# Pixel transfers dealt out to the SyncE and ScalarE queues, and one gate matmul moved, in a vision-transformer layer on eight cores

## The chip, the cores and the metric

The kernel runs on all 8 cores of one Trainium2 chip, each core with its own four images. The metric is device microseconds of the slowest core for one execution. The cores do not talk to each other: a core that is late makes the whole execution late.

## What is computed

A batch of 32 images is cut into 16x16 patches, projected to 192 features, given a class token, and sent through one attention layer and one mixture-of-experts layer.

```python
h = patches @ W_proj.T + b_proj                 # 64 tokens per image, 768 -> 192
h = concatenate([cls_tok, h], axis=1)           # one class token ahead of them
h = h + attn(layernorm(h))                      # 12 heads of 64, causal
x2 = layernorm(h)
scores = sigmoid(x2 @ gate_weight.T)            # 8 experts in 4 groups, top 2 of the top 2 groups
y = sum over experts of cw[:, e] * ((silu(x2 @ w1[e].T) * (x2 @ w3[e].T)) @ w2[e].T)
h = h + y + shared_expert(x2)
```

## The kernel before

Each core has 256 patch tokens, handled as two tiles of 128 (tile 0 and tile 1, two images each), and one class token, which is the same for all images and is computed beside them. Everything is float32, and each engine has its program written out by hand with semaphores between them. No planner or scheduler changes the order: the order in the code of an engine is the order on that engine.

**Loading.** SyncE issues all large loads on its own DMA queue. `pix0` holds, for each of six chunks of 128 pixel features, the projection weights (192 columns) and the pixels of tile 0 (128 columns). It comes in three transfers of two chunks (line 187), called p0, p1 and p2 here. `pix1` holds the pixels of tile 1 in two transfers of three chunks (line 189), called r0 and r1. Then come the two halves of the query and key weights (lines 191 and 193), the value weights (195), the output weights (197), the expert weights (200) and the down projections (201). From the second half of the query and key weights on, each issue waits for one pixel transfer: line 193 for p1, line 195 for p2, line 197 for r0, line 200 for r1. ScalarE issues three small loads on the other queue, at the start of its program: the class token (line 675, four rows), the projection bias into row 0 of `brow` (line 677, one row, after GpSimd has cleared `brow` in line 225), and the output bias (line 678, one row).

**Embedding.** TensorE's program runs matmuls on constants to bridge the wait (`keep_warm`, line 302), then the chunks of p0 (`embed`, line 308), then the bias for both tiles (`embed_bias`, line 318), then the chunks of p1, the turn of the class token (line 544), four more `keep_warm` matmuls, the chunks of p2, and tile 1's chunks of r0 and r1. The layer norm of tile 0 runs on VectorE, GpSimd and ScalarE meanwhile. TensorE then turns tile 0 (`turn_tile`, line 321) and makes its queries and keys (line 338 on), which need the first half of the query and key weights.

**Gate and experts.** After attention, `turn_tile` turns the normalised tokens of each tile, and ScalarE and VectorE copy the turned features to `x2_a` (features 0 to 127) and `x2_d` (features 128 to 191, kept twice, in rows 0 to 63 and 64 to 127). The gate logits of three groups (tile 0, tile 1, class token) go to one bank, by `gate_a` (line 480) for the first 128 features and `gate_d` (line 485) for the other 64. `gate_done` is raised by `gate_d(1)`. ScalarE then takes the exponential (line 715), loads the table of Silu (line 717), and VectorE runs the 16 steps of `route`, with `product(0)` put in after step 8 and `product(1)` after step 15 (line 857 is the product). The hidden layer is made by `hidden_a` (line 503, 128 features) and `hidden_d` (line 513, the other 64) for eight jobs. Job 4's `hidden_a` writes to the bank that `product(0)` reads, so it waits for that product:

```python
if n == 3:
    pe.wait_ge(gate_exp, 1)
elif n >= 4:
    pe.wait_ge(f_prod, n - 3)
```

The down projections (line 526) and the sums on VectorE (line 871) end the kernel, with the class token's expert sum made by GpSimd (lines 283 to 296) and put in by one matmul (line 532).

Of the kernel before, what the change touches and what calls it, by code (L numbers as in the profile page):

```python
# [12 lines left out]
P = 128  # L13
# [7 lines left out]
def vit_tower(nc, first, second, rows, rows_b, w_qk, w_v, w_o, w_ffn, w_2, out):  # L21
# [7 lines left out]
    DR = D - P  # L29
# [3 lines left out]
    NR = NE - 1  # L33
# [13 lines left out]
    with ExitStack() as ctx:  # L47
        def sb(name, shape, dt=F32):
            return ctx.enter_context(nc.sbuf_tensor(name, shape, dt))

        def sem(name):
            return ctx.enter_context(nc.semaphore(name))
# [4 lines left out]
        def bank(n):  # L57
            return pair[n // 2][:, n % 2, :]
# [10 lines left out]
        pix0 = sb("pix0", [P, KC, D + P])  # L69
        pix1 = sb("pix1", [P, KC, P])  # L70
# [8 lines left out]
        gate_w = wqk[:, 1, 3 * HF:3 * HF + 2 * NR].rearrange("p (a e) -> p a e", e=NR)  # L79
        gbias = wqk[:, 1, 3 * HF + 2 * NR:3 * HF + 3 * NR]  # L80
        c_row = sb("c_row", [IMG, D])
        brow = sb("brow", [P, D])
# [15 lines left out]
        x2_a, x2_d = (sb(n, [P, TC]) for n in ("x2_a", "x2_d"))  # L98
# [15 lines left out]
        cxb = sb("cxb", [P, 2, P])  # L114
# [13 lines left out]
        d_pix0 = [sem(f"d_pix0_{n}") for n in range(3)]  # L128
        d_pix1 = [sem(f"d_pix1_{n}") for n in range(2)]
        d_qk = [sem(f"d_qk{n}") for n in range(2)]  # L130
        d_ffn = [sem(f"d_ffn{n}") for n in range(3)]
        d_brow, cst_zero, brow_zero, cst_set, cvrow_kept, cv_turned = (sem(n) for n in (
            "d_brow", "cst_zero", "brow_zero", "cst_set", "cvrow_kept", "cv_turned"))
# [36 lines left out]
        def tile_columns(t):  # L170
            return slice(0, P) if t == 0 else slice(P + 1, TC)
# [11 lines left out]

        @block.sync
        def _(sp):
            for n in range(3):
                sp.dma_start(pix0[:, 2 * n:2 * n + 2, :], first[n]).then_inc(d_pix0[n], 16)
            for n in range(2):
                sp.dma_start(pix1[:, 3 * n:3 * n + 3, :], second[n]).then_inc(d_pix1[n], 16)

            sp.dma_start(wqk[:, 0, :], w_qk[0]).then_inc(d_qk[0], 16)
            sp.wait_ge(d_pix0[1], 16)
            sp.dma_start(wqk[:, 1, :], w_qk[1]).then_inc(d_qk[1], 16)
            sp.wait_ge(d_pix0[2], 16)
            sp.dma_start(wv[:], w_v).then_inc(d_v, 16)
            sp.wait_ge(d_pix1[0], 16)
            sp.dma_start(wo[:], w_o).then_inc(d_o, 16)
            sp.wait_ge(d_pix1[1], 16)
            for n in range(3):
                sp.dma_start(wffn[:, n, :], w_ffn[n]).then_inc(d_ffn[n], 16)  # L200
            sp.dma_start(w2[:], w_2).then_inc(d_w2, 16)

            sp.wait_ge(yc_kept, 1)
            sp.dma_start(out[0:IMG, :], c_out[:]).then_inc(stored, 16)
            sp.wait_ge(y_added, NT * NE - 1)
            sp.dma_start(out[IMG:IMG + P, :], y_out[:, 0, :]).then_inc(stored, 16)
            sp.wait_ge(y_added, NT * NE)
            sp.dma_start(out[IMG + P:IMG + 2 * P, :], y_out[:, 1, :]).then_inc(stored, 16)
            sp.wait_ge(stored, 48)

        @block.gpsimd
        def _(pool):
# [7 lines left out]
            def inverse_deviation(var, done, value):  # L220
                pool.wait_ge(done, value)
                nc.gpsimd.tensor_tensor(var, var, power[0:var.shape[0], :], ALU.pow).then_inc(done, 1)  # L222

            nc.gpsimd.memset(ones[:], 1.0).then_inc(ones_set, 1)
            nc.gpsimd.memset(brow[:], 0.0).then_inc(brow_zero, 1)
            nc.gpsimd.memset(power[:], -0.5)
            nc.gpsimd.memset(cst[:], 0.0).then_inc(cst_zero, 1)
            step(nc.gpsimd.memset(ident[:], 0.0))
# [70 lines left out]
        def _(pe):  # L299
# [176 lines left out]
            def gate_a(g):  # L476
                if g == 2:
                    pe.wait_ge(cxb_done, 1)
                a = x2_a[:, tile_columns(g)] if g < 2 else cxb[:, 0, :]
                pe.matmul(bank(2)[:, g * NR:(g + 1) * NR], a, gate_w[:, 0, :], start=(g == 0), stop=False,  # L480
                          skip_group_check=True)

            def gate_d(g):
                d = x2_d[0:DR, tile_columns(g)] if g < 2 else cxb[0:DR, 1, :]
                mm = pe.matmul(bank(2)[:, g * NR:(g + 1) * NR], d, gate_w[0:DR, 1, :], start=False, stop=True,
                               skip_group_check=True)
                if g == 1:
                    mm.then_inc(gate_done, 1)

            def hidden_a(n):  # L490
                c0, count, x0, width, b = FFN[n]
                if n in (2, 3, 4, 5, 6, 7):
# [5 lines that stand above are left out]
                for i in range(count):  # L498
                    g, e = divmod(c0 + i, EG)
                    pe.wait_ge(d_ffn[g], 16)  # L500
                    for m in range(2):
                        w = (2 * e + m) * P
                        pe.matmul(bank(b + m)[:, i * width:(i + 1) * width], wffn[:, g, w:w + P],  # L503
                                  x2_a[:, x0:x0 + width], start=(i == 0), stop=False, skip_group_check=True)

            def hidden_d(n):
                c0, count, x0, width, b = FFN[n]
                for i in range(count):
                    g, e = divmod(c0 + i, EG)
                    for m in range(2):  # L510
                        rows = slice(m * DR, (m + 1) * DR)
                        w = (2 * EG + e) * P
                        mm = pe.matmul(bank(b + m)[:, i * width:(i + 1) * width], wffn[rows, g, w:w + P],  # L513
                                       x2_d[rows, x0:x0 + width], start=False, stop=True, skip_group_check=True)
                mm.then_inc(f_done, 1)
# [27 lines left out]
            for part in range(2):  # L543
                mm = pe.transpose(bank(7)[:, part * IMG:(part + 1) * IMG], c_xn1[:, part * P:(part + 1) * P],
                                  ident[0:IMG, 0:IMG])
# [45 lines left out]
            turn_tile(1, xn2, xn2_done, 4, x2_turned)  # L591
            pe.wait_ge(x2_dve, 1)
            gate_d(0)
            gate_d(2)
            hidden_d(0)
            pe.wait_ge(x2_act, 2)
            gate_a(1)
            hidden_a(1)
            pe.wait_ge(x2_dve, 2)
            gate_d(1)  # L600
            hidden_d(1)
            for n in (2, 3, 4):
                hidden_a(n)
# [13 lines left out]
        def _(act):  # L617
# [9 lines left out]
            def keep_h0(t):  # L627
                act.wait_ge(ln1[t], 1)
                nc.scalar.copy(h0[:, t, :], bank(t)[:, 0:D]).then_inc(h0_kept, 1)
# [37 lines left out]
            def silu_of(n):  # L667
                _, count, _, width, b = FFN[n]
                act.wait_ge(f_done, n + 1)
                if n >= 3:  # L670
                    act.wait_ge(f_prod, n - 2)
                nc.scalar.activation(silu[:, n % 3, 0:count * width], bank(b)[:, 0:count * width], ACT.Silu  # L672
                                     ).then_inc(f_silu, 1)

            nc.scalar.dma_start(c_row[:], rows).then_inc(d_rows, 16)
            act.wait_ge(brow_zero, 1)
            nc.scalar.dma_start(brow[0:1, :], rows_b[0:1]).then_inc(d_brow, 16)
            nc.scalar.dma_start(bo_row[:], rows_b[1:2]).then_inc(d_bo, 16)
            keep_h0(0)
            keep_x1_a(0)  # L680
# [324 lines left out]
```

## Time and profile before

| | us |
|---|---|
| median of 3 runs | 66.1 |
| lowest and highest of them | 65.44 and 66.12 |
| the profiled execution | 65.45 |
| span of its slowest core (core 1) | 63.7 |
| spans of the eight cores | 62.5 to 63.7 |
| TensorE busy, share of that span | 93% |
| VectorE, GpSimd, ScalarE busy | 54%, 36%, 34% |

The span runs from a core's first to its last instruction; the time of the execution holds what lies around it too (65.45 - 63.7 = 1.75 us here). All rows are of core 1 unless a core is named. Times in rows are microseconds from the span's start. PE is TensorE, PEld its weight loads, DVE VectorE, ACT ScalarE, POOL GpSimd, and SPq and ACTq are the instructions by which SyncE and ScalarE issue transfers. Idle time in square brackets stands ahead of the row, with what ended it.

### The profile page before, as it was taken

To read this page: it belongs to the slowest core of one execution; us is meant where nothing else is said; L and a number is where in the kernel's file an instruction comes from. 1 tells how busy PE (TensorE), PEld (TensorE's weight loads), DVE (VectorE), ACT (ScalarE), POOL (GpSimd) and SP (SyncE) were. 2 spreads that over 40 slices of the span, in tenths; PEclk is the share of its full clock that TensorE was granted. 3 is DMA by queue.
4 is the path that set the end of the run, shared out by engine and by line. 5 is a ranking of instruction groups with operands and counts; after the bars stand their busy time and mean duration, and the time that the engine had idled before them with its cause. 6 is when DMAs were issued, how large, how long until landed. Compare 5 with 4: busy or idle time off the path is not lost.

```text
span 63.7 us, 1488 instructions; the slowest of 8 cores (62.5 to 63.7 us)
## 1 busy us (share of the span) xinstructions
PE 58.9 (93%) x573; PEld 46.5 (73%) x573; DVE 34.6 (54%) x111; ACT 21.3 (34%) x61; POOL 23.2 (36%) x54
## 2 busy tenths in 40 slices
PE   5999999799999999999999798999999999999920
PEld 1359667699879897564698796899867787899900
DVE  0044104854165568589765937310598900999950
ACT  0700002226595495839390401010860702400000
POOL 5437003060001999940003031500001599988200
PEclk9999999999999999999999999999999999999999
DMA  0597999999999852000000000000000000000003
GB/s 0 168 258 196 267 295 285 301 342 321 336 364 305 320 213 80 4 0 5 10 0 0 5 0 0 0 10 0 0 0 0 0 0 0 0 5 0 0 20 106
DMA packets 2187, 6.71 MB, mean 105 GB/s; under 512 B 250, under 2 KB 772, under 8 KB 2180
## 3 DMA queue, kind: packets, MB, share of 16 engines
q1 hardware_dynamic: 2168, 6.61, 33.4%
q8 instruction: 4, 0.07, 0.4%
q14 instruction: 3, 0.02, 0.1%
q10 hardware_dynamic: 12, 0.00, 0.0%
HBM read 6.42 MB, written 0.20 MB: 104 GB/s over the span
## 4 chain that ended last, share of the span: by engine, by line
PE 61%; DMA 13%; DVE 10%; issue 6%; SPq 3%; ACT 2%; DVEq 1%
DMA pix<-second 13%; PE pair L503 11%; PE pair L467 7%; PE pair L355 5%; PE pair L338 5%; PE pair L513 5%; PE pair L366 4%; PE pair L346 4%; DVE y_out L871 4%; PE pair L321 4%; DVE hid L857 3%; PE pair L373 3%; PE pair L450 2%; PE pair L421 2%; PE pair L308 2%
## 5 line engine op out<-in xcount | busy, mean ns | idle before, releaser
L503 PE MATMUL pair<-x_a,wffn 128*128 128x257 f32 (+2 forms) x48 | 9.2, 338 | 0.4 <-ACT x_a L711 0.3
L503 PEld LDWEIGHTS pair<-x_a,wffn 128*128 128x128 f32 x48 | 7.1, 190 | 1.8 <-DVE hid L857 0.8
L526 PE MATMUL pair<-w,hid 128*128 128x192 f32 x36 | 6.3, 329 | 0.0
L222 POOL TENSOR_TENSOR mv<-mv,power 128x1 f32<-128x1 f32 x4 | 2.2, 550 | 10.8 <-DVE mv L747 10.8
L526 PEld LDWEIGHTS pair<-w,hid 128*128 128x128 f32 x36 | 5.8, 190 | 0.3 <-issue 0.3
L302 PE MATMUL pair<-const-bfloat16-1.0 128*128 128x512 bf16 x13 | 5.0, 551 | 0.8 <-PEq L994 0.8
L308 PEld LDWEIGHTS pair<-pix 128*128 128x128 f32 x24 | 4.5, 213 | 1.6 <-DMA pix<-first 1.1
L308 PE MATMUL pair<-pix 128*128 128x192 f32 x24 | 5.3, 363 | 0.1
L513 PE MATMUL pair<-x_d,wffn 64*128 64x257 f32 (+2 forms) x48 | 5.4, 344 | 0.0
L871 DVE SCALAR_TENSOR_TENSOR y_out<-pair,g_w,y_out 128x192 f32<-128x192 f32 x16 | 5.4, 408 | 0.0
L857 DVE TENSOR_TENSOR hid<-pair,silu 128x257 f32<-128x257 f32 (+2 forms) x8 | 3.5, 454 | 3.1 <-ACT silu L672 3.0
L636 ACT ACTIVATE q<-pair,wqk 128x128 f32<-128x128 f32 x12 | 3.5, 365 | 4.6 <-PE pair L357 4.6
L672 ACT ACTIVATE silu<-pair 128x257 f32<-128x257 f32 (+2 forms) x8 | 3.2, 406 | 5.3 <-PE pair L513 5.1
L513 PEld LDWEIGHTS pair<-x_d,wffn 64*128 64x128 f32 x48 | 4.0, 186 | 0.9 <-issue 0.7
L467 PE MATMUL pair<-wo,z 128*128 128x192 f32 x24 | 4.3, 329 | 0.4 <-ACT z L663 0.4
L467 PEld LDWEIGHTS pair<-wo,z 128*128 128x128 f32 x24 | 3.8, 190 | 0.5 <-ACT z L663 0.5
L338 PE MATMUL pair<-x_a,wqk 128*128 128x128 f32 x24 | 3.6, 286 | 0.3 <-ACT x_a L620 0.3
L222 POOL TENSOR_TENSOR c_mv<-c_mv,power 4x1 f32<-4x1 f32 x2 | 1.1, 540 | 7.8 <-DVE c_mv L731 7.8
L355 PE MATMUL pair<-x_d,wqk 64*128 64x128 f32 x24 | 3.7, 289 | 0.0
L357 PE MATMUL pair<-xs_d,wqk 64*128 64x128 f32 x24 | 3.7, 289 | 0.0
L302 PEld LDWEIGHTS pair<-const-bfloat16-1.0 128*128 128x128 bf16 x13 | 1.5, 126 | 3.0 <-issue 2.7
L770 DVE TENSOR_REDUCE smax<-pair 128x6 f32<-128x390 f32 x4 | 2.2, 561 | 2.5 <-PE pair L421 2.5
(140 smaller groups left out, 109.9 us busy)
## 6 DMA issues: line engine op xcount, KB each, us to landing
wffn<-w_ffn SPq DMA_DIRECT2D x3, 576.0 KB, 11.7
wqk<-w_qk SPq DMA_DIRECT2D x2, 588.0 KB, 8.5
pix<-first SPq DMA_DIRECT2D x3, 320.0 KB, 5.3
w<-w SPq DMA_DIRECT2D x1, 864.0 KB, 14.0
wv<-w_v SPq DMA_DIRECT2D x1, 576.0 KB, 8.6
wo<-w_o SPq DMA_DIRECT2D x1, 576.0 KB, 9.6
pix<-second SPq DMA_DIRECT2D x2, 192.0 KB, 7.5
out<-y_out SPq DMA_DIRECT2D x2, 96.0 KB
```

The lines of the kernel that those rows point to most:

```text
L302: pe.matmul(dst[:, 0:columns], warm, nc.const_aps.tensor(1.0, [P, columns], BF16), start=True, stop=True)
L308: mm = pe.matmul(bank(t)[:, 0:D], x, pix0[:, c, 0:D], start=(t == 0 and c == 0), stop=(c == KC - 1))
L338: pe.matmul(bank(b)[:, j * P:(j + 1) * P], wqk[:, half, j * P:(j + 1) * P], x_a[:, t, :], start=(j == 0), stop=False, skip_group_check=True)
L355: pe.matmul(bank(b)[:, j * P:(j + 1) * P], wqk[0:DR, half, c], x_d[:, t, :], start=False, stop=True, skip_group_check=True)
L357: mm = pe.matmul(bank(b + 1)[:, j * P:(j + 1) * P], wqk[DR:P, half, c], xs_d[DR:P, t, :], start=False, stop=True, skip_group_check=True)
L467: mm = pe.matmul(bank(2 + t)[:, 0:D], z[:, j, t, :], wo[:, j, :], start=(j == 0), stop=(j == HP - 1))
L503: pe.matmul(bank(b + m)[:, i * width:(i + 1) * width], wffn[:, g, w:w + P], x2_a[:, x0:x0 + width], start=(i == 0), stop=False, skip_group ...
L513: mm = pe.matmul(bank(b + m)[:, i * width:(i + 1) * width], wffn[rows, g, w:w + P], x2_d[rows, x0:x0 + width], start=False, stop=True, ski ...
L526: mm = pe.matmul(down_bank(c, t)[:, 0:D], hid[:, c, tile_columns(t)], w2[:, c, :], start=True, stop=True)
L636: ins = nc.scalar.activation(q[:, jj, t * P:(t + 1) * P], bank(4 + 2 * (n % 2))[:, j * P:(j + 1) * P], ACT.Identity, bias=bq[:, jj:jj + 1])
L857: nc.vector.tensor_tensor(hid[:, c0:c0 + count, x0:x0 + width], bank(b + 1)[:, 0:count * width].rearrange("p (e c) -> p e c", c=width), si ...
L871: ins = nc.vector.scalar_tensor_tensor(out=y_out[:, t, :], in0=src, scalar=g_w[:, t, c - 1:c], in1=y_out[:, t, :], op0=ALU.mult, op1=ALU.add)
```

## The change

Three edits. The two transfers p1 and r0 move from SyncE's queue to ScalarE's, behind the projection bias and ahead of the output bias; SyncE keeps p0, p2, r1 and all weights, and its waits stay. GpSimd clears `brow` before `ones` instead of after it. `gate_d(1)` stands directly behind `gate_a(1)`, ahead of `hidden_a(1)`, and for that group it multiplies 128 rows instead of 64; rows 64 to 127 of the gate weights are zeros there, and rows 64 to 127 of `x2_d` hold the second copy of the features.

```diff
-            for n in range(3):
+            for n in (0, 2):
                 sp.dma_start(pix0[:, 2 * n:2 * n + 2, :], first[n]).then_inc(d_pix0[n], 16)
-            for n in range(2):
-                sp.dma_start(pix1[:, 3 * n:3 * n + 3, :], second[n]).then_inc(d_pix1[n], 16)
+            sp.dma_start(pix1[:, 3:6, :], second[1]).then_inc(d_pix1[1], 16)
...
+            nc.gpsimd.memset(brow[:], 0.0).then_inc(brow_zero, 1)
             nc.gpsimd.memset(ones[:], 1.0).then_inc(ones_set, 1)
-            nc.gpsimd.memset(brow[:], 0.0).then_inc(brow_zero, 1)
...
-                d = x2_d[0:DR, tile_columns(g)] if g < 2 else cxb[0:DR, 1, :]
-                mm = pe.matmul(bank(2)[:, g * NR:(g + 1) * NR], d, gate_w[0:DR, 1, :], start=False, stop=True,
+                rows = P if g == 1 else DR
+                d = x2_d[0:rows, tile_columns(g)] if g < 2 else cxb[0:rows, 1, :]
+                mm = pe.matmul(bank(2)[:, g * NR:(g + 1) * NR], d, gate_w[0:rows, 1, :], start=False, stop=True,
                                skip_group_check=True)
...
             gate_a(1)
-            hidden_a(1)
             pe.wait_ge(x2_dve, 2)
             gate_d(1)
+            hidden_a(1)
             hidden_d(1)
...
             nc.scalar.dma_start(brow[0:1, :], rows_b[0:1]).then_inc(d_brow, 16)
+            nc.scalar.dma_start(pix0[:, 2:4, :], first[1]).then_inc(d_pix0[1], 16)
+            nc.scalar.dma_start(pix1[:, 0:3, :], second[0]).then_inc(d_pix1[0], 16)
             nc.scalar.dma_start(bo_row[:], rows_b[1:2]).then_inc(d_bo, 16)
```

ScalarE's issues at the start of its program, before; `c_row` is the class token, `brow` the projection bias, `bo_row` the output bias:

```order
L675 DMA c_row<-rows 4x192
L677 DMA brow<-rows_b 1x192 [waits brow_zero]
L678 DMA bo_row<-rows_b 1x192
L629 ACT_TABLE_LOAD
L629 COPY h<-pair 128x192 [waits ln1_0]
```

The same place now:

```order
L676 DMA c_row<-rows 4x192
L678 DMA brow<-rows_b 1x192 [waits brow_zero]
L679 DMA pix<-first 128x640
L680 DMA pix<-second 128x384
L681 DMA bo_row<-rows_b 1x192
L630 ACT_TABLE_LOAD
L630 COPY h<-pair 128x192 [waits ln1_0]
```

p1 and r0 stand third and fourth there, behind the bias row, and the table load comes two issues later.

SyncE's issues at the start of its program, before (`first` is p0 to p2, `second` r0 and r1):

```order
L187 DMA pix<-first 128x640 x3
L189 DMA pix<-second 128x384 x2
L191 DMA wqk<-w_qk 128x1176
L193 DMA wqk<-w_qk 128x1176 [waits d_pix0_1]
L195 DMA wv<-w_v 128x1152 [waits d_pix0_2]
```

The same place now:

```order
L187 DMA pix<-first 128x640 x2
L188 DMA pix<-second 128x384
L190 DMA wqk<-w_qk 128x1176
L192 DMA wqk<-w_qk 128x1176 [waits d_pix0_1]
L194 DMA wv<-w_v 128x1152 [waits d_pix0_2]
```

SyncE's queue now holds p0, p2, r1 and the first weights in this order; the wait for p1 is now a wait for a transfer of the other queue.

TensorE around the gate, before (L480 and L485 are the two parts of the gate, L503 and L513 the two parts of the hidden layer):

```order
L485 MATMUL pair<-wqk,cxb 128x8
L513 MATMUL pair<-x_d,wffn 128x129 x6
L480 MATMUL pair<-wqk,x_a 128x8
L503 MATMUL pair<-x_a,wffn 128x128 x6
L485 MATMUL pair<-wqk,x_d 128x8
L513 MATMUL pair<-x_d,wffn 128x128 x6
L503 MATMUL pair<-x_a,wffn 128x257 x6
```

The same place now (line numbers are one lower or higher):

```order
L486 MATMUL pair<-wqk,cxb 128x8
L514 MATMUL pair<-x_d,wffn 128x129 x6
L479 MATMUL pair<-wqk,x_a 128x8
L486 MATMUL pair<-wqk,x_d 128x8
L504 MATMUL pair<-x_a,wffn 128x128 x6
L514 MATMUL pair<-x_d,wffn 128x128 x6
L504 MATMUL pair<-x_a,wffn 128x257 x6
```

The last gate matmul moved ahead of the six matmuls of tile 1's `hidden_a`.

## Rows read from the trace of the kernel before

**Rows 1.** Spans and granted clock of two cores.

```profile
core 1: 63.7 us, clock 0.999
...
core 4: 62.5 us, clock 1.000
```

**Rows 2.** Chain that ended last: start, duration, what.

```profile
2.58 8.00 DMA pix<-second
...
12.42 0.91 PE pair L338 x6
...
47.55 1.13 PE pair L503 x4
...
50.19 2.80 PE pair L503 x12
```

**Rows 3.** Timeline of the first 13 us: start, duration, engine, line, operation.

```profile
0.73 0.53 ACTq L675 DMA_DIRECT2D c_row<-rows  x1
...
0.74 1.33 SPq L187 DMA_DIRECT2D pix<-first  x3
...
0.88 0.26 POOL L225 MEMSET brow<- 128x192 f32 x1
...
1.30 0.23 ACTq L677 DMA_DIRECT2D brow<-rows_b  x1
...
1.56 0.36 ACTq L678 DMA_DIRECT2D bo_row<-rows_b  x1
...
6.50 0.33 SPq L193 DMA_DIRECT2D wqk<-w_qk  x1
6.53 0.62 PEld L308 LDWEIGHTS pair<-pix 128*128 128x128 f32 x4 [0.31 <-DMA pix<-first]
...
8.59 0.33 SPq L195 DMA_DIRECT2D wv<-w_v  x1
...
9.97 0.32 ACT L629 COPY h<-pair 128x192 f32<-128x192 f32 x1 [6.73 <-DVE stats L741]
```

**Rows 4.** Timeline of core 4, the earliest core, same stretch.

```profile
5.66 0.68 PEld L308 LDWEIGHTS pair<-pix 128*128 128x128 f32 x4
...
7.44 2.68 PEld L308 LDWEIGHTS pair<-pix 128*128 128x128 f32 x16
...
11.21 0.91 PE L338 MATMUL pair<-x_a,wqk 128*128 128x128 f32 x6 [0.19 <-DMA wqk<-w_qk]
```

**Rows 5.** DMA queues, 3.1 to 3.5 us: packets, MB, share; q10 is ScalarE's queue.

```profile
q10 hardware_dynamic: 2, 0.00, 0.7%
```

**Rows 6.** DMA queues, 3.5 to 6 us; q1 is SyncE's queue, no other moved.

```profile
q1 hardware_dynamic: 218, 0.49, 92.8%
```

**Rows 7.** DMA queues, 6 to 6.3 us.

```profile
q1 hardware_dynamic: 47, 0.09, 85.0%
q10 hardware_dynamic: 2, 0.00, 0.9%
```

**Rows 8.** Timeline around the gate, 41 to 48 us.

```profile
41.44 0.29 DVE L815 COPY x_d<-pair 128x128 f32<-128x128 f32 x1 [0.65 <-PE pair L321]
...
42.89 1.58 PE L503 MATMUL pair<-x_a,wffn 128*128 128x128 f32 x12
...
44.63 0.93 PE L513 MATMUL pair<-x_d,wffn 64*128 64x128 f32 x11
44.83 0.19 ACT L715 ACTIVATE g_t<-pair 128x24 f32<-128x24 f32 x1 [3.22 <-PE pair L485]
45.03 1.28 ACT L717 ACT_TABLE_LOAD   x1
...
46.94 0.56 DVE L857 TENSOR_TENSOR hid<-pair,silu 128x387 f32<-128x387 f32 x1
```

**Rows 9.** Timeline of the class token's expert sum, near the end.

```profile
58.70 0.59 POOL L296 TENSOR_TENSOR ysum<-ysum 128x192 f32<-128x192 f32 x1
59.56 0.35 PEld L532 LDWEIGHTS pair<-ysum,ones 128*128 128x128 f32 x2
```

## The prediction, made before the changed kernel ran

> **What bounds the kernel now.** I read the spans of the cores first, then the chain that ended last, then the timeline of the two places that the change touches, then the DMA queues in short stretches. The spans differ by 1.2 us between the first and the last core [rows 1]. The chain says where that comes from [rows 2]: it runs over a pixel transfer for its first 10 us, and from the first query matmul (line 338, at 12.42 us in core 1) on nearly all of it is TensorE. In core 4 that matmul starts at 11.21 [rows 4]. From there to the end core 1 takes 63.7 - 12.42 = 51.28 us and core 4 62.5 - 11.21 = 51.29 us [rows 1, 2, 4]. So the kernel is two parts: a start whose length depends on when transfers land, which differs by core, and a rest of 51.3 us that is the same everywhere. The slowest core's start decides. In the rest, TensorE waits for VectorE in the expert stage: the product of line 857 runs from 46.94 to 47.50, and the chain takes up TensorE's line 503 at 47.55 [rows 2, 8]. The three edits fall on the start (pixels, bias) and on that one wait (gate).
>
> **The bias row's clearing: nothing.** ScalarE issues the class token until 0.73 + 0.53 = 1.26 and the bias row at 1.30; GpSimd had cleared `brow` by 0.88 + 0.26 = 1.14 [rows 3]. The issue waited for ScalarE itself, not for the clearing. Cover: that first issue. If the clearing were the later one it would cost at most 0.26 us of a row that is wanted only after p0.
>
> **The gate: 0.33 us off.** The gate's last matmul now needs VectorE's copy of line 815, which ends at 41.44 + 0.29 = 41.73 [rows 8], while `hidden_a(1)`, ahead of which it now stands, began at 42.89 and ended at 44.47 [rows 8]. So the added wait is empty, and what is queued behind it (`hidden_a(1)`) isn't held. The matmul itself is moved, not added; I take its 128 rows to cost what its 64 rows cost, since both have eight columns. The exponential then starts about 1.55 us earlier than 44.83 (those 1.58 us, less a little), at about 43.3. Behind it on ScalarE come the table load of 1.28 us and the first Silu, both as early, so the first product starts near 45.4 instead of 46.94 [rows 8]. TensorE asks for it after jobs 2 and 3 of `hidden_a`, which start at 44.63 + 0.93 = 45.56 and need two thirds of a block. An undisturbed block of twelve records takes 2.80 us; the block with the wait ran from 45.56 to 47.55 + 1.13 = 48.68, that is 3.12 us [rows 2, 8]. The difference, 0.32 to 0.33 us, is all that the wait costs, and the product now ends at about 45.95, ahead of the request at 45.56 + 1.87 = 47.4. Bounds: 0 if the moved matmul costs TensorE as much as the wait did, 0.5 if the product's whole lateness was on the path; I take the measured 0.33. Next in line is GpSimd's class-token sum, which ends at 58.70 + 0.59 = 59.29, before TensorE's matmul on it at 59.56 [rows 9]. TensorE moves up by 0.33, to 59.23, but the sum starts from the gate's weights, which come about 1.5 us earlier, so it doesn't become the bound.
>
> **The pixels.** An issue costs SyncE 1.33 / 3 = 0.44 us [rows 3]. Two fewer bring its first weight issue forward by 0.9 us, but that weight transfer stands behind the pixels in the same queue and can't move sooner. On ScalarE two issues (0.9 us) delay the first table load; it has nothing else to do until 9.97, after 6.73 idle us [rows 3], so this is hidden.
>
> What counts is the order in which the DMA engines take the two queues. ScalarE's queue already carried two single rows. The bias row was issued at 1.30 and moved with its completion between 3.1 and 3.5; the output bias was issued at 1.56, and from 3.5 to 6 us no packet of that queue moved while SyncE's moved 218; it moved between 6 and 6.3 [rows 3, 5 to 7]. The landing of p1 released SyncE's next issue at 6.50 [rows 3]. So on the engine that carried those rows, one row went after p0 and the next only after p1: a queue gets one transfer per turn, and a waiting transfer waits for the whole transfer of the other queue. Fed into the new order: on most engines p0, then p1 from ScalarE's queue (issued at about 1.57), then p2, r0, r1, which is the order of before. But on the engine that has the bias row, that row takes ScalarE's turn after p0, p2 takes SyncE's, and p1 goes third. A transfer has landed when its last engine is done, so p1 lands when that engine has moved three large transfers instead of two.
>
> Its time, for core 1: not before 7.5 (the second row moved at about 6.1, one more transfer of 0.33 MB at the 0.09 MB per 0.3 us of that moment takes 1.1, and p1's landing came 0.2 to 0.5 after the row) and not after 8.59, when all of p2 had landed [rows 3, 7]. I take 7.65, near the lower end, since one engine is seldom the last of 16. In core 1 TensorE started p1's chunks at 6.53, having waited [rows 3]. How long the rest of the start takes, where no transfer is late, core 4 shows: 11.21 - 5.66 = 5.55 us from p1's chunks to line 338 [rows 4], with p2's chunks 7.44 - 5.66 = 1.78 after p1's, so that p2 at 8.59 is no longer waited for (7.65 + 1.78 = 9.43). That gives 7.65 + 5.55 = 13.20 instead of 12.42: +0.78 us. Bounds: if the pixels land earlier everywhere, core 4 is a floor, since its line 338 waited 0.19 us for the query weights [rows 4], which stand behind the pixels in either order; half of the way from core 1 to it is -0.6; if p1 lands with p2, 8.59 + 5.55 = 14.14, +1.72.
>
> **Sum.** 65.45 - 0.33 + 0.78 = 65.90 us for an execution like the profiled one. That execution was 0.65 under the median of 66.1, so for the median 66.1 + 0.45 = 66.55 us, 0.7% more. A measurement of this kernel tells about 1% (0.66 us) from no change.
>
> **The rivals.**
>
> 1. *The two queues make no difference.* All transfers are issued by 3 us either way and the engines are full from then on, 92.8% of 16 engines between 3.5 and 6 [rows 6]. If p1 keeps its place on every engine, because the bias row and p1 go in one turn, only the gate is left: 66.1 - 0.33 = 65.77. For it: total bytes and engines are the same. Against it: the two single rows went in different turns. The Trainium skill has this as a rule, in "DMA: Bandwidth & Descriptors", section "Issuing engines are not separate DMA queues": all issuing engines share the same DMA engines, and a second one saves only the time of issuing. By that rule this rival would be the result; the trace agrees that issuing is short beside the transfers.
>
> 2. *Slower.* p1 and p2 end together on many engines, because the queues alternate in smaller pieces than transfers, or because p1, issued 0.4 us later than p2, isn't there yet when p0 ends, so that p2 goes first. Place: TensorE's wait ahead of p1's chunks. Price: 14.14 - 12.42 = 1.72, less 0.33: 66.1 + 1.39 = 67.49. It decides from p1 landing after about 8.3 in the slowest core. For it: p0's engines end around 3.1 to 3.5, close to when p1's issue, ended near 2.0, can have reached them. Against it: the long stillness of ScalarE's queue in [rows 6], which small turns would not leave. The skill's page named above, in "Queues, rings and completion order", says that an engine changes rings only at packet boundaries, with some 9 to 17 descriptors in a packet. By that rule a turn is about a transfer's share of one engine, not a row, which the trace bears out.
>
> 3. *Faster.* Two queues keep more requests under way and the early transfers land sooner: the slowest core starts its queries midway between cores 1 and 4, at (12.42 + 11.21) / 2 = 11.8, -0.6. With the gate 66.1 - 0.93 = 65.17. For it: 218 packets in 2.5 us are only 0.49 MB, 196 GB/s, against 0.3 MB per us a moment later [rows 6, 7]. Against it: the engines were busy all that time, so the packets were slow, not missing.
>
> **How the numbers follow.** My forecast 0.40, rival 1 0.28, rival 2 0.16, rival 3 0.16. The forecast's own range is 66.3 to 67.0 (p1 at 7.4 to 8.1). 1% around 66.1 is 65.44 to 66.76. Faster: three quarters of rival 3 (0.12) and a quarter of rival 1 by scatter of the landings (0.07), 0.19. Slower: rival 2 nearly whole (0.15) and a third of the forecast (0.13), 0.28. Within 1%: the remaining 0.53. The range of 8 in 10 leaves out the outer half of rivals 2 and 3 and little of the tails: 65.3 to 67.4.
>
> **What would show it.** In the profile after: TensorE's weight loads of p1's chunks waiting for a pixel transfer in most cores, until 7 to 8 us in the slowest; SyncE's issue of the second query weights, which waits for p1, as late; line 338 at 13 us or more in the slowest core, and some 51.0 us from there to the end instead of 51.3; the exponential of the gate about 1.5 us earlier against line 338, and TensorE's hidden blocks without the idle 0.33. The forecast is wrong if p1's chunks start where they did, if the rest isn't shorter by 0.3, or if the pause ahead of p1 lowers TensorE's granted clock, which stood at 0.999 and 1.000 [rows 1] and for which nothing is set aside.

## The result, and the profile after

The changed kernel takes 69.13 us (median of 4 runs, 68.29 to 69.59), beside 65.91 us for the kernel before on the same chip (4 runs, 65.44 to 66.12): a ratio of 1.039, with a 95% interval of 1.033 to 1.045. The forecast was 66.55 us, with a range up to 67.4. It was wrong: where 0.45 us more was predicted, the change costs 2.6 us by the ratio and 3.2 by the medians. Medians here count every run of a kernel and ratios only runs in which no die was slowed (of the changed kernel 68.78 and 68.29 us), and where fewer than two such runs exist the time is told without a ratio. The profiled execution of the changed kernel took 68.78 us.

Line numbers of the changed kernel differ by one to three from before: `embed` is line 307, the bias 317, `keep_warm` 301, the first query matmul 337, `gate_d` 486, `hidden_a` 504. SyncE's issue that waits for p1 is line 192, for p2 194, for r0 196, for r1 199. In an experiment that adds lines they lie a little further on.

Spans and granted clock of the cores (full is 2.4 GHz):

```profile
core 0: 67.0 us, clock 0.975
...
core 2: 65.4 us, clock 1.000
...
core 7: 66.6 us, clock 0.974
```

Against [rows 1] every core is longer, and two of them also ran for a while at the lower clock. The chain that ended last, now in core 0 (start, duration, what):

```profile
1.59 7.18 DMA pix<-first
...
11.14 4.07 PE pair L307 x16
...
15.77 0.91 PE pair L337 x6
```

In [rows 2] the chain went over r1, the last pixel transfer, and reached the queries at 12.42. Now it goes over p1, from ScalarE's issue at 1.59 to its landing at 8.77, and reaches the queries at 15.77. The timeline of core 0 shows who waits (idle time ahead of a row, and what ended it, in brackets):

```profile
4.33 0.92 PE L307 MATMUL pair<-pix 128*128 128x192 f32 x4
5.09 0.81 PE L317 MATMUL pair<-brow,ones 128*128 128x192 f32 x4
8.79 0.33 SPq L192 DMA_DIRECT2D wqk<-w_qk  x1
8.82 0.92 PE L307 MATMUL pair<-pix 128*128 128x192 f32 x4 [2.92 <-DMA pix<-first]
9.17 0.43 SPq L194 DMA_DIRECT2D wv<-w_v  x1
...
10.93 4.28 PE L307 MATMUL pair<-pix 128*128 128x192 f32 x16
11.81 0.33 SPq L196 DMA_DIRECT2D wo<-w_o  x1
...
15.77 0.91 PE L337 MATMUL pair<-x_a,wqk 128*128 128x128 f32 x6 [0.34 <-ACT x_a L621]
```

TensorE stands 2.92 us ahead of p1's chunks. SyncE's issue of line 194, which needs p2, follows line 192 without a wait of its own, so p2 was in first. It is so in all eight cores: p1 releases line 192 between 6.87 and 8.89 us, where in the kernel before it landed between 4.8 and 6.5. Core 2 has p1 as late as core 0:

```profile
8.92 0.92 PE L307 MATMUL pair<-pix 128*128 128x192 f32 x4 [3.09 <-DMA pix<-first]
...
10.86 3.10 PE L307 MATMUL pair<-pix 128*128 128x192 f32 x16
...
14.52 0.91 PE L337 MATMUL pair<-x_a,wqk 128*128 128x128 f32 x6 [0.31 <-ACT x_a L621]
```

but starts its queries 1.25 us earlier. The sixteen records of the last pixel chunks take 4.28 us in core 0 and 3.10 in core 2 (2.76 where nothing is late). The stretches of core 0 say why; the columns are the stretch, its length, TensorE busy with its records, the granted clock, the DMA share and GB/s:

```profile
5.00:6.00 1.00, 0.90 (x6) 1.00 0.36 28
6.00:8.00 2.00, 0.00 (x0) 1.00 0.94 256
8.00:10.00 2.00, 1.18 (x7) 1.00 0.95 281
10.00:11.00 1.00, 1.00 (x5) 0.79 0.90 200
11.00:12.00 1.00, 1.00 (x5) 0.50 0.80 223
...
14.00:16.00 2.00, 1.66 (x12) 1.00 1.05 279
```

TensorE did nothing from 6 to 8 us, and a little later its granted clock fell to 0.50, that is from 2.4 to 1.2 GHz, until 14 us. In core 7 it fell likewise, after a pause of 2.29 us; in core 2, after 3.09, it did not. The DMA queues of core 0 from 2 to 4.5 us (q1 is SyncE's, q10 ScalarE's; packets, MB, share):

```profile
q1 hardware_dynamic: 265, 0.63, 99.5%
q10 hardware_dynamic: 16, 0.02, 7.6%
```

p0 and p2 together are 0.66 MB. They are nearly done when p1, of 0.33 MB, has moved 0.02. The other cores agree: by 4.0 us SyncE's queue had moved 0.47 to 0.60 MB in the eight cores, which is all of p0 and much of p2, and ScalarE's 0.00 to 0.04.

The gate, in core 1, answers to [rows 8]:

```profile
43.63 0.39 PE L479 MATMUL pair<-wqk,x_a 128*128 128x8 f32 x2
...
43.88 0.37 PE L486 MATMUL pair<-wqk,x_d 128*128 128x8 f32 x2
...
44.10 1.58 PE L504 MATMUL pair<-x_a,wffn 128*128 128x128 f32 x12
44.28 0.19 ACT L718 ACTIVATE g_t<-pair 128x24 f32<-128x24 f32 x1 [1.69 <-PE pair L486]
...
46.39 0.56 DVE L860 TENSOR_TENSOR hid<-pair,silu 128x387 f32<-128x387 f32 x1
...
46.48 2.87 PE L504 MATMUL pair<-x_a,wffn 128*128 128x257 f32 x12
```

The exponential starts while the six matmuls of `hidden_a(1)` have just begun, the product ends at 46.95 and TensorE's next block of twelve runs through without its stop. From the first query matmul to the end it is now 50.88 to 50.98 us in six cores, against 51.20 to 51.29 in the eight cores before. In cores 0 and 5 it is 51.23 and 51.25. They have the gate's gain too: from the gate matmul of line 479 to the end core 0 takes 67.0 - 46.28 = 20.72 us and core 1 64.3 - 43.63 = 20.67, against 63.7 - 42.65 = 21.05 in core 1 before. What they lose again arises in the attention stage, where TensorE's weight loads stand idle for 0.42 us ahead of line 413 (at 28.12 in core 0, at 26.30 in core 5), ended by nothing that the profile shows. Core 1 has no such gap. The kernel with the gate alone has one of 0.48 us there in core 7, with all pixels in their old places, so the two queues are not needed for it. Its cause stays open.

### The profile page after: what moved, and what is told of

It reads as the page before. It is cut to its first block, busy times and chain, and to the rows that moved or that the text cites. A ratio compares the mean times of both kernels' runs of the same rounds, so it can differ in the third digit from the quotient of the medians.

```text
span 67.0 us, 1488 instructions; the slowest of 8 cores (64.2 to 67.0 us)
## 1 busy us (share of the span) xinstructions
PE 59.4 (89%) x573; PEld 47.6 (71%) x573; DVE 34.9 (52%) x111; ACT 21.5 (32%) x61; POOL 23.3 (35%) x54
## 4 chain that ended last, share of the span: by engine, by line
PE 70%; DMA 11%; DVE 6%; issue 5%; ACT 2%; ACTq 1%; DVEq 0%
PE pair L504 13%; DMA pix<-first 11%; PE pair L307 7%; PE pair L466 6%; PE pair L514 6%; PE pair L354 5%; PE pair L337 5%; PE pair L365 4%; PE pair L345 4%; DVE y_out L874 4%; PE pair L320 4%; PE pair L372 3%; PE pair L449 2%; PE pair L420 2%; DVE hid L860 2%
## 5 line engine op out<-in xcount | busy, mean ns | idle before, releaser
L307 PE MATMUL pair<-pix 128*128 128x192 f32 x24 | 6.1, 413 | 2.9 <-DMA pix<-first 2.9
L307 PEld LDWEIGHTS pair<-pix 128*128 128x128 f32 x24 | 5.5, 251 | 3.9 <-DMA pix<-first 3.7
L643 ACT ACTIVATE k<-pair,wqk 128x128 f32<-128x128 f32 x12 | 3.6, 386 | 0.0
```

Source lines behind the costliest of these rows:

```text
L307: mm = pe.matmul(bank(t)[:, 0:D], x, pix0[:, c, 0:D], start=(t == 0 and c == 0), stop=(c == KC - 1))
L643: ins = nc.scalar.activation(k[:, jj, 2 * t:2 * t + 2, 0:NQ], bank(5 + 2 * (n % 2))[:, j * P:(j + 1) * P].rearrange("p (i c) -> p i c", c=NQ),
```

## The experiments

Theory after reading the trace: p1's lateness is one of order (SyncE's p2 goes ahead of it), and the clock after the pause comes on top. Rivals: the second queue as such, or r0 beside the first weights.

**The gate alone** (the kernel before with the two edits of `gate_d(1)` and nothing else; the 128 rows as in the change).

```diff
             gate_a(1)
-            hidden_a(1)
             pe.wait_ge(x2_dve, 2)
             gate_d(1)
+            hidden_a(1)
```

> The kernel before with the gate edit alone. If the gate edit is worth the TensorE wait that it removes, about 0.35 us less than before: 65.5 to 65.6, ratio 0.995, and the rest from line 338 on takes 50.9 us instead of 51.28. Rival: what it gives is lost elsewhere, ratio 1.000.

65.46 us against 65.59, ratio 0.9975 (0.994 to 1.001). The rest after the first query matmul was 50.9 us in seven cores, as expected, but the slowest core started its queries at 12.71, later than the 12.42 of before, so the time alone settles nothing. The last experiment below takes it up again.

**The pixels alone** (the changed kernel with the gate as before).

```diff
             gate_a(1)
+            hidden_a(1)
             pe.wait_ge(x2_dve, 2)
             gate_d(1)
-            hidden_a(1)
```

> The changed kernel with the gate as before: the two queues and the bias row's order alone. If the parts add up, 3.5 us over before, about 69.4. Rival: the gate edit has a part in the loss, then clearly under 69.

69.59 us (68.71 to 70.28, 6 runs), against 65.59 (65.25 to 66.17, 17 runs) for the kernel before. p1's chunks start at 6.8 to 8.6 us, and no core starts its queries before 13.38, where the latest core of the kernel before did at 12.42. The loss comes with the pixels; the gate has no part in it.

**One queue, p1 behind p2** (all pixels on SyncE's queue in the order p0, p2, p1, r0, r1; ScalarE as before).

```diff
-            for n in (0, 2):
+            for n in (0, 2, 1):
                 sp.dma_start(pix0[:, 2 * n:2 * n + 2, :], first[n]).then_inc(d_pix0[n], 16)
-            sp.dma_start(pix1[:, 3:6, :], second[1]).then_inc(d_pix1[1], 16)
+            for n in range(2):
+                sp.dma_start(pix1[:, 3 * n:3 * n + 3, :], second[n]).then_inc(d_pix1[n], 16)
```

> All pixels on SyncE's queue as before, but in the order p0, p2, p1, r0, r1, with the gate edit. If p1 coming third is the whole loss, p1 lands where p2 landed before (7 to 8.6) and the time is near that of the changed kernel, 68.5 to 69.3. If r0 beside the first weights has its own share, this kernel lacks that share: 66.8 to 67.8.

68.26 us (67.07 to 69.53, 4 runs), between the two times that were expected. Core 0:

```profile
8.12 0.33 SPq L193 DMA_DIRECT2D wqk<-w_qk  x1
8.15 0.92 PE L308 MATMUL pair<-pix 128*128 128x192 f32 x4 [1.60 <-DMA pix<-first]
```

p1 lands at 7.2 to 8.6 us over the eight cores without any second queue. So the order p0, p2, p1 by itself makes p1 as late as the change does (6.9 to 8.9 there). How much of the time it accounts for, these four runs leave open: they lie 1.5 to 3.9 us over the kernel before, with the gate's gain in them.

**p1 alone on ScalarE's queue, and r0 alone.** From the changed kernel, r0 goes back to SyncE's queue ahead of r1:

```diff
+            sp.dma_start(pix1[:, 0:3, :], second[0]).then_inc(d_pix1[0], 16)
             sp.dma_start(pix1[:, 3:6, :], second[1]).then_inc(d_pix1[1], 16)
...
-            nc.scalar.dma_start(pix1[:, 0:3, :], second[0]).then_inc(d_pix1[0], 16)
```

or p1 goes back between p0 and p2:

```diff
-            for n in (0, 2):
+            for n in (0, 1, 2):
...
-            nc.scalar.dma_start(pix0[:, 2:4, :], first[1]).then_inc(d_pix0[1], 16)
```

> The changed kernel, but r0 stays on SyncE's queue (p0, p2, r0, r1, then the weights); only p1 goes to ScalarE's queue behind the bias row. Theory (p1 is taken behind p2 on every DMA engine because its request comes later, and that is most of the loss): p1's chunks wait until 7 to 8.8 us as in the changed kernel, tile 1's chunks wait no longer, the slowest core starts its queries at 14.3 to 15.7, time 67.7 to 69.2. Rival (most of the loss is r0, which shares the engines with the first weights): at most 66.8.

> The changed kernel, but p0, p1 and p2 stay on SyncE's queue in this order (then r1 and the weights); only r0 goes to ScalarE's queue. Theory: p1's chunks start at 5.7 to 6.6 us as before and TensorE's clock doesn't fall; r0, which now stands beside r1 and the first weights, lands 0.5 to 1.3 us later than before and tile 1's chunks wait for it: 65.7 to 66.8. Rival (r0 beside the weights is most of the loss): 67.5 or more.

p1 alone: 69.88 us (68.28 to 70.33, 5 runs), p1's chunks at 7.4 to 9.1, with a mean granted clock of 0.95 to 0.974 in three cores. p1's move alone is enough for a loss like the whole one, and the rival (at most 66.8) is out. The sizes were missed: the time lies over the expected 67.7 to 69.2, and core 2, whose clock is the lowest, starts its queries at 17.18 instead of 15.7 at most. r0 alone: 66.18 us, ratio 1.003 (0.999 to 1.007), within the expected range. The gate's gain is in it, so r0's move costs about 0.9% (1.003 against the 0.994 of the last experiment), 0.6 us. Where, core 5 shows:

```profile
9.69 0.33 SPq L194 DMA_DIRECT2D wv<-w_v  x1
9.71 2.87 PE L307 MATMUL pair<-pix 128*128 128x192 f32 x16 [1.22 <-DMA pix<-first]
10.06 0.57 SPq L196 DMA_DIRECT2D wo<-w_o  x1
```

It isn't r0 that is late, as was expected (line 196 follows without a wait), but p2, beside which r0 was moved: it lands at 7.9 to 9.7 instead of 6.8 to 8.6.

**Six more constant matmuls ahead of the wait for p1.**

```diff
             for t in range(NT):
                 embed_bias(t)
+            keep_warm(6, bank(5))
             pe.wait_ge(d_pix0[1], 16)
```

> The changed kernel with six more constant matmuls (about 1.3 us) between the bias and the wait for p1, so that TensorE's pause there is 1.6 us at most instead of 2.9; the transfers are as in the changed kernel. Theory (about 1.3 us of the slowest cores' loss is the granted clock that falls to 0.50 after the long pause): no core falls to 0.50 ahead of its queries, the slowest core starts them at about 14.5, time 67.4 to 68.0. Rival (the clock is not the matter, the landing alone sets the slowest core): 68.8 to 69.4, as the changed kernel.

68.23 us (67.44 to 68.44, 4 runs), ratio 1.033 (1.025 to 1.040): a little over the expected 67.4 to 68.0, and under the rival's 68.8. Against the ratio of the changed kernel, 1.039 (1.033 to 1.045), a gain in the whole time isn't shown, as the intervals overlap. What is shown is the clock. In the profiled execution all eight cores stand at 1.000, and in the four runs together one core of 32 has 0.974, where in the four runs of the changed kernel 13 of 32 have 0.975 or less. Core 7 is the best comparison, first in the changed kernel, then here:

```profile
8.67 1.65 PE L307 MATMUL pair<-pix 128*128 128x192 f32 x4 [2.29 <-DMA pix<-first]
...
15.72 0.91 PE L337 MATMUL pair<-x_a,wqk 128*128 128x128 f32 x6 [0.20 <-ACT x_a L621]
```

```profile
8.83 0.92 PE L307 MATMUL pair<-pix 128*128 128x192 f32 x4 [1.80 <-DMA pix<-first]
...
14.32 0.91 PE L337 MATMUL pair<-x_a,wqk 128*128 128x128 f32 x6 [0.18 <-ACT x_a L622]
```

p1's chunks start as late, and the queries come sooner: the lower clock was worth 7.05 - 5.49 = 1.56 us there. What bounds then, in core 2, is r0:

```profile
12.62 2.22 PE L307 MATMUL pair<-pix 128*128 128x192 f32 x12 [1.30 <-DMA pix<-second]
...
15.39 0.79 PE L337 MATMUL pair<-x_a,wqk 128*128 128x128 f32 x5 [0.34 <-ACT x_a L622]
```

**Can a second queue be used in the right order?** Three tries. First, ScalarE issues p1 as its very first instruction, ahead of the class token and the bias row:

```diff
+            nc.scalar.dma_start(pix0[:, 2:4, :], first[1]).then_inc(d_pix0[1], 16)
             nc.scalar.dma_start(c_row[:], rows).then_inc(d_rows, 16)
             act.wait_ge(brow_zero, 1)
             nc.scalar.dma_start(brow[0:1, :], rows_b[0:1]).then_inc(d_brow, 16)
-            nc.scalar.dma_start(pix0[:, 2:4, :], first[1]).then_inc(d_pix0[1], 16)
```

> The changed kernel, but ScalarE issues p1 as its very first transfer, ahead of the class token and the bias row. Theory of arrival: an engine takes transfers in the order in which they reach it, and p1 came after p2 only because ScalarE issued it 0.4 us later; then p1 lands by about 6 us, the long wait ahead of its chunks goes, and what is left is r0, which shares the engines with the first weights: 66.3 to 67.2. Rival, sharing: the two queues are served side by side whatever the order, p1 and p2 land together near 8 us: 68 or more.

69.85 us (68.28 to 70.97, 4 runs): the theory missed, and the time is the rival's (68 or more). p1's request was now made at the same 0.74 us as p0's. In four cores p0 itself came late (its chunks at 6.6 to 7.0 us instead of 4.3 to 4.7), with p1 0.2 to 0.9 us behind it: the two queues were served side by side. In the other four p1 was in by 5.0 to 5.3, but three of them waited for the bias row, which stood behind p1. Second, the deal turned round:

```diff
-            for n in (0, 2):
+            for n in (0, 1):
...
-            sp.dma_start(pix1[:, 3:6, :], second[1]).then_inc(d_pix1[1], 16)
+            sp.dma_start(pix1[:, 0:3, :], second[0]).then_inc(d_pix1[0], 16)
...
-            nc.scalar.dma_start(pix0[:, 2:4, :], first[1]).then_inc(d_pix0[1], 16)
-            nc.scalar.dma_start(pix1[:, 0:3, :], second[0]).then_inc(d_pix1[0], 16)
+            nc.scalar.dma_start(pix0[:, 4:6, :], first[2]).then_inc(d_pix0[2], 16)
+            nc.scalar.dma_start(pix1[:, 3:6, :], second[1]).then_inc(d_pix1[1], 16)
```

> The changed kernel with the deal turned round: SyncE issues p0, p1, r0 and the weights, ScalarE issues p2 and r1 behind the bias row. Two queues as in the changed kernel, but what is wanted second (p1) reaches the engines before what is wanted third (p2). Theory (order of the requests decides, the second queue by itself costs nothing): p1's chunks start at 5.7 to 6.8 us, 65.2 to 66.3. Rival (two queues with large transfers are served side by side, whatever came first, so p1 and p2 end together): p1's chunks wait until 7 us or later and the time is 67 or more.

68.18 us (66.73 to 70.09, 4 runs), ratio 1.012 (1.006 to 1.018). p1's chunks start at 5.9 to 6.8, as the theory said, but the time isn't the expected 65.2 to 66.3. r1, now on ScalarE's queue, is late in every core: it lands at 10.9 to 12.2, and TensorE waits 0.3 to 1.6 us for it. Core 4, and its two queues from 8 to 9 us:

```profile
12.09 1.30 SPq L199 DMA_DIRECT2D wffn<-w_ffn  x3
12.12 1.24 PE L307 MATMUL pair<-pix 128*128 128x192 f32 x6 [1.19 <-DMA pix<-second]
```

```profile
q1 hardware_dynamic: 68, 0.21, 70.2%
q10 hardware_dynamic: 39, 0.06, 19.0%
```

While r1 waits to be finished, SyncE's queue moves 0.21 MB, mostly weights that are wanted later, and ScalarE's 0.06. With the first weights held back until r0 has landed (on top of that deal):

```diff
+            sp.wait_ge(d_pix1[0], 16)
             sp.dma_start(wqk[:, 0, :], w_qk[0]).then_inc(d_qk[0], 16)
```

> The kernel with p2 and r1 on ScalarE's queue, whose SyncE queue now waits for r0 before it issues the first half of the query weights; these are late on purpose and the queries will wait for them, so what is read is when r1 lands, not the time. Theory (r1 lands at 10.9 to 12.2 us there because the first weights, on the other queue, are served beside it): with the weights held r1 lands at 9.5 to 10.8. Rival (ScalarE's queue is slower or later by itself): r1 lands at 10.9 to 12.2 again.

TensorE's sixteen records of the last chunks run without a stop in all eight cores (they start at 7.6 to 8.9 us and take 2.76 to 3.06), and r1's are the last six of them, so r1 was in when those began, at about 9.3 to 10.6. So in this one execution the weights beside r1 were the cause, not the queue that it was in. It took 70.26 us, late by its own edit: in seven cores the queries waited for the weights.

Third, p1's request ahead of p2's by as much as it had been behind: the class token's and output bias's rows go to SyncE between p0 and p2, once with r0 on ScalarE's queue and once without it.

```diff
-            for n in (0, 2):
-                sp.dma_start(pix0[:, 2 * n:2 * n + 2, :], first[n]).then_inc(d_pix0[n], 16)
+            sp.dma_start(pix0[:, 0:2, :], first[0]).then_inc(d_pix0[0], 16)
+            sp.dma_start(c_row[:], rows).then_inc(d_rows, 16)
+            sp.dma_start(bo_row[:], rows_b[1:2]).then_inc(d_bo, 16)
+            sp.dma_start(pix0[:, 4:6, :], first[2]).then_inc(d_pix0[2], 16)
...
-            nc.scalar.dma_start(c_row[:], rows).then_inc(d_rows, 16)
...
-            nc.scalar.dma_start(bo_row[:], rows_b[1:2]).then_inc(d_bo, 16)
```

> The changed kernel with the two small rows (class token and output bias) moved to SyncE's queue, between p0 and p2, and nothing else: ScalarE issues the bias row, p1 and r0, SyncE p0, the two rows, p2, r1 and the weights. So p1's request is made some 0.3 us ahead of p2's instead of 0.4 behind it. Theory (an engine takes large transfers in the order in which they reach it, whichever queue they are in): p1's chunks start at 5.5 to 6.8 us, TensorE's clock stays up, r0 and p2 share as in the kernel with r0 alone on ScalarE's queue, 65.8 to 67.0. Rival (what follows p0 in SyncE's own queue goes ahead of the other queue in any case): p1's chunks start at 7 to 9 us as in the changed kernel, 68.3 to 69.5.

> As the kernel with p1 ahead of p2, but r0 is back on SyncE's queue: ScalarE issues only the bias row and p1. Theory (arrival decides; r0 on the other queue is the rest of the loss, some 0.5 us): all transfers move in the order of the kernel before, and with the gate's 0.35 us off the time is 65.0 to 65.9. Rival (any large transfer on a second queue costs, as p0, p1 and p2 are served side by side): 66.5 or more.

69.91 us (68.42 to 70.79, 5 runs) and 68.86 us (67.36 to 70.05, 5 runs; ratio 1.029, 1.020 to 1.038). Both miss the theory's numbers, and the second lies where its rival put it (66.5 or more). The profiles show a split: in five cores p1 landed by 6.3 us, in the others, cores 2, 4 and 7 in both kernels, at 7.7 to 9.0. The second of them, core 2 and then core 3 (here line 195 is the issue that p1 releases, 189 is p2's):

```profile
1.57 0.37 ACTq L681 DMA_DIRECT2D pix<-first  x1
1.88 0.36 SPq L189 DMA_DIRECT2D pix<-first  x1
...
8.85 0.33 SPq L195 DMA_DIRECT2D wqk<-w_qk  x1
```

```profile
1.96 0.36 SPq L189 DMA_DIRECT2D pix<-first  x1
...
5.51 0.33 SPq L195 DMA_DIRECT2D wqk<-w_qk  x1
```

The issues lie alike; the queues of the two cores from 5 to 7 us do not (core 2 first):

```profile
q1 hardware_dynamic: 157, 0.29, 69.8%
q10 hardware_dynamic: 28, 0.06, 20.3%
```

```profile
q1 hardware_dynamic: 218, 0.36, 94.1%
q10 hardware_dynamic: 3, 0.00, 0.1%
```

In core 2 most of p1 is in by 5 us, but its last packets trickle in beside 0.29 MB of SyncE's. Since a core waits for the last packet and the kernel for the last core, three cores of eight are enough to lose it all. That both profiles have the same three is no property of these cores: in other runs of the two kernels cores 0, 1, 3, 5 and 6 are among those with spans of 65.5 us or more. To tell "p2 moves beside it" from "ScalarE's queue is late in some cores", SyncE waited for p1 before it issued p2:

```diff
+            sp.wait_ge(d_pix0[1], 16)
             sp.dma_start(pix0[:, 4:6, :], first[2]).then_inc(d_pix0[2], 16)
```

> The kernel with p1 ahead of p2 and only p1 and the bias row on ScalarE's queue, where SyncE now waits for p1's landing before it issues p2 and all that follows; p2, r0 and r1 are late on purpose, so what is read is p1's landing, not the time. There p1 had landed by 5.0 to 5.8 us in five cores and only at 7.7 to 8.9 in three. Theory (in those three cores p2 was served beside p1 on some engines, which stretches p1's last packets): with p2 held p1 lands by 6.3 us in all eight cores. Rival (ScalarE's queue is itself late in some cores): p1 lands at 7 us or later in one to three cores again.

p1 landed at 4.75 to 6.17 us in seven cores and in core 2, the latest, at

```profile
6.55 0.36 SPq L190 DMA_DIRECT2D pix<-first  x1
```

No core was near 7.7 to 9.0, so what moves beside p1 was the cause, as far as one execution shows it; one core lies 0.25 over the theory's bound. (It took 70.39 us, because all later pixels are held.)

**The pixels undone** (the changed kernel with all pixel transfers on SyncE's queue in the old order; gate and clearing stay).

```diff
-            for n in (0, 2):
+            for n in range(3):
...
-            sp.dma_start(pix1[:, 3:6, :], second[1]).then_inc(d_pix1[1], 16)
+            for n in range(2):
+                sp.dma_start(pix1[:, 3 * n:3 * n + 3, :], second[n]).then_inc(d_pix1[n], 16)
...
-            nc.scalar.dma_start(pix0[:, 2:4, :], first[1]).then_inc(d_pix0[1], 16)
-            nc.scalar.dma_start(pix1[:, 0:3, :], second[0]).then_inc(d_pix1[0], 16)
```

> The changed kernel with all pixel transfers back on SyncE's queue in the order before; the gate and the clearing of the bias row stay changed. Theory: from the first query matmul to the end 50.9 us instead of 51.25 in each core, the start as before, 0.35 off the time: a ratio of 0.993 to 0.997. Rival (the gain ahead is taken back by a later wait): 0.998 to 1.003.

65.59 us (12 runs) against 66.01 (17 runs): ratio 0.994 (0.991 to 0.997), 0.4 us, with the rest in core 1 at 63.6 - 12.71 = 50.9:

```profile
core 1: 63.6 us, clock 1.000
```

```profile
12.71 0.94 PE L338 MATMUL pair<-x_a,wqk 128*128 128x128 f32 x6 [0.58 <-DMA wqk<-w_qk]
```

It takes 0.4 us (0.2 to 0.6) less than the kernel before, and is the version to keep.

## Why the prediction was wrong, step by step

**What bounds the kernel: right in the main.** There is a start set by landings, and a rest that is the same everywhere to 0.4 us. The start accounts for all the loss: 15.77 - 12.42 = 3.35 us, where the two profiled executions differ by 3.33. But the prediction followed core 1, the slowest before, and core 0 ended last now; and part of the start is the clock and no landing.

**Bias row: right.** In the changed kernel its issue still follows ScalarE's own class-token issue (1.33 us in core 0, against 1.34 before), so the earlier clearing bought nothing.

**Gate: right.** The mean rest of 51.25 us became 50.91 in six cores, 0.34 where 0.33 was predicted, and by the path that was predicted: the product is no longer waited for. The pixels-undone kernel measures 0.4 (0.2 to 0.6). In the core that ended last the gap ahead of line 413 took it back.

**Pixels: the first step that failed is "on most engines p0, then p1 from ScalarE's queue (issued at about 1.57), then p2".** It came from the two single rows, which had moved in different turns of the queues [rows 5 to 7]. That reading assumed that both queues always have work. But p2 was issued at 1.2 to 1.6 us, right behind p0, and p1 at 1.6 to 1.96: when p0 was done with, p2 was there and p1 was not. So p1 went third nearly everywhere, not only on the engine that carries the bias row, and the reason given for taking 7.65, near the lower end, fell with it. The bytes of the two queues show the order; that p1 had not reached the engines when p0 ended is inferred from the times of the issues. In core 1, for which 7.65 was worked out, p1's chunks started even earlier, at 7.27; but the eight cores spread from 6.90 to 8.92, and in the core that ended last it was 8.82. Rival 2 named exactly this (p1 "isn't there yet when p0 ends, so that p2 goes first") and got a chance of 0.16 on the strength of an argument, the stillness of ScalarE's queue, that says nothing of which transfer comes first. Its price was too low too: 67.49 has p1 at 8.59 in the slowest core and nothing for the clock.

**The 5.55 us from p1 to the queries: right where the clock stayed.** Core 2 took 14.52 - 8.92 = 5.60. Core 0 took 15.77 - 8.82 = 6.95 and core 7 7.05. That is the second step that failed, and the largest term: for the pause's effect on TensorE's clock nothing was set aside, though the prediction named it as a sign of being wrong. It was worth 1.4 us in the core that ended last. That it was the clock, the kernel with six more constant matmuls shows, in whose profiled execution no clock fell.

The sum of the misses closes. Forecast for an execution like the profiled one 65.90; p1 later by 8.82 - 7.65 = 1.17; the clock 6.95 - 5.55 = 1.40; the gate's gain missing in core 0, 51.23 - 50.95 = 0.28. Together 68.75, against 68.78. These are the rows of one execution taken apart, so that they add up is no further evidence.

**r0: not priced at all.** The prediction followed p1 and p2 and left r0 out. In the changed kernel it shares the engines with r1 and the first weights and lands at 10.5 to 11.8 instead of 7.7 to 9.1 (by SyncE's issue that waits for it), which TensorE's weight loads feel in five cores, by 0.35 to 1.8 us, though not in the two that ended last. In the kernel in which the clock is held up it bounds the core that ends last.

**The rivals.** That two queues make no difference is refuted: the Trainium skill's page "DMA: Bandwidth & Descriptors", section "Issuing engines are not separate DMA queues", says that issuing from several engines saves only issuing time, as all share the same DMA engines. The sharing agrees with the runs (r0 moved beside p2 made p2 late), but the order in which transfers land changed, and the kernel lost 2.6 us. The faster rival (early transfers land sooner) failed too; no dealing tried here beat the single queue. The Trainium skill's page "DMA: Bandwidth & Descriptors", section "Queues, rings and completion order", has each engine go round the queues that have work. The held p2 agrees with that: p1 landed by 6.55 us in all cores with nothing large beside it, and at 7.7 to 8.85 in three with p2 beside it. Such going round would stretch a transfer, and not put an earlier issue first; the prediction took it for an order.

## What to carry to other kernels

Where transfers are wanted one after another and the DMA engines are busy anyway, try one queue in the order of need first: here every dealing to two queues was slower (ratios from 1.003 up, against 0.994). A transfer on another queue stood behind what was issued before it (p1 behind p2 in all eight cores) and, in some cores, beside what was issued after it, and what counts is its last packet in the last of the cores. Before moving an issue, write down when each request is made on both engines (the issue rows of the timeline give it to 0.1 us) and ask which transfer is waiting when the engine comes free. And price a new pause of TensorE twice: for itself, and for the clock behind it.

## What the runs showed of the hardware that was not expected

Order between two queues is a race at this scale: with p1's issue 0.3 to 0.4 us ahead of p2's in every core, five cores had p1 by 6.3 us and three at 7.7 to 9.0. What decides in a core, stays open; the issue times of the cores agree to 0.1 us, and from run to run other cores are long.

There is a slow stretch of the traffic at about 5 us that the prediction ran into. The view of stretches counts a packet where it starts, and by it core 0 starts 28 GB/s from 5 to 6 us in the changed kernel and 149 in the kernel before, between stretches of 218 to 281. The engines were not idle: from 4 to 6 us in the changed kernel their share is 1.04 (1 is all sixteen busy) at 136 GB/s, and from 6 to 8 us 0.94 at 256, so the packets took longer. In core 0 of the kernel before p1 was in by 4.88, ahead of most of it; now p1 moves in it and behind it. Its cause wasn't tried.

After a pause in its matmuls TensorE's granted clock fell from 1.00 to 0.50 in some cores (2.92 and 2.29 us, cores 0 and 7 of the changed kernel) and not in others (3.09 us, core 2). What decides between them stays open. In core 7 of the kernel with p1 issued first, four pixel records took 1.65 us at 6.88, as at 0.50 in core 7 of the changed kernel, instead of 0.92, while the clock row of that stretch read 1.00. That trace holds no record of the clock in that core before 13.3 us, so the 1.00 is no measurement there, and the durations are the safer witness.
